# Experts in groups of four, four and two blocks of rows instead of five groups of two

## The edit

Groups become of unequal size: two, four and four blocks for the first expert, four, four and two for the others. The upward products of a four-block group have 492 columns, one bank of PSUM for each slice of hidden units (four banks in turn); the turned rows have two banks, the results two. POOL's buffers go from six to five and its read-ahead from four groups to three. The big streams of the earlier stages, no longer needed by then, are allocated where the experts' stage can reuse their room. The adds of a group wait, at each second block, for all adds before.

```diff
+SIZES = (2, 4, 4) + (4, 4, 2) * (EXPERTS - 1)
+WIDEST, K = max(SIZES), len(SIZES) // EXPERTS
-        HELD, AHEAD = 6, 4
+        HELD, AHEAD = 5, 3
+        turned, hidden_banks, result_banks = (m.bank[0], m.bank[7]), m.bank[1:5], (m.bank[5], m.bank[6])
             def name(n):
                 if n >= HELD:
-                    pool.wait_ge(added, 32 * (n - HELD + 1))
-                for i in range(2):
+                    pool.wait_ge(added, 16 * block_of(n - HELD + 1))
+                for i in range(size(n)):
...
                 pool.wait_ge(*ED("res", n))
-                if n:
-                    pool.wait_ge(added, 32 * n)
-                for i in range(2):
+                for i in range(size(n)):
+                    g = block_of(n) + i
+                    if i % 2 == 0 and g:
+                        pool.wait_ge(added, 16 * g)
                     pool.indirect_dma_start(
                         out=out[:, :], out_offset=bass.IndirectOffsetOnAxis(ap=token(n, i), axis=0),
                         in_=res[n % 2][:, i, :], in_offset=None, compute_op=ALU.add).then_inc(added, 16)
...
                 for f in range(FT):
-                    if f % 2 == 0 and begun(n, 1):
-                        pe.wait_ge(*EA(f"gelu{f + 1}", n - 1))
+                    if f >= 4:
+                        pe.wait_ge(*EA(f"gelu{f - 4}", n))
+                    elif n:
+                        pe.wait_ge(*EA(f"gelu{f + 4}", n - 1))
                     for k in range(KH):
-                        for x, w in PARTS:
-                            last = pe.matmul(m.bank[1 + f // 2][:, (f % 2) * GROUP:(f % 2 + 1) * GROUP],
+                        for x, h in PARTS:
+                            last = pe.matmul(hidden_banks[f % 4][:, 0:w], w1[h][:, k, f * P:(f + 1) * P],
+                                             xg[n % 2][x][:, k, 0:w], start=(k == 0 and (x, h) == PARTS[0]),
...
             def down(n, slot, turn):
                 yield 2
-                if begun(n, 2):
-                    pe.wait_ge(*ED("res", n - 2))
+                if n:
+                    pe.wait_ge(*ED("full", n - 1))
                 pe.wait_ge(*HD("lower3", n))
-                for i in range(2):
+                for i in range(size(n)):
```

More of the change, by code:

```diff
@@ L39 @@
 FT = HIDDEN // P
+SIZES = (2, 4, 4) + (4, 4, 2) * (EXPERTS - 1)
+WIDEST, K = max(SIZES), len(SIZES) // EXPERTS
+assert all(sum(SIZES[i:i + K]) == BLOCKS for i in range(0, len(SIZES), K))
 LN_EPS, HEAD_EPS = 1e-5, 0.00064
@@ L134, in alloc @@
     m.ident = sb("ident", [P, P])
-    m.x = sb("x_stream", [P, TILES, CH])
-    m.y = sb("y_stream", [P, TILES, CH])
     m.mod = [None, sb("mod1", [P, 6, CH])]
@@ L162, in sb @@
         return ctx.enter_context(nc.sbuf_tensor(name, shape, dt))
+    m.x = sb("x_stream", [P, TILES, CH])
+    m.y = sb("y_stream", [P, TILES, CH])
     m.mod[0] = sb("mod0", [P, 6, CH])
@@ L1629, in pair, with size, block_of, landed @@
             return [sb(f"{name}_{part}", shape, FP32R) for part in ("upper", "lower")]
+        N = EXPERTS * K
+        HELD, AHEAD = 5, 3
+        def size(n):
+            return SIZES[n]
+        def block_of(n):
+            return sum(SIZES[:n])
+        def landed(n):
+            return 16 * sum(size(u) for u in range(n % HELD, n + 1, HELD))
         w1 = pair("d_w1", [P, KH, HIDDEN])
         w2 = pair("d_w2", [P, FT, CH])
-        HELD, AHEAD = 6, 4
[L1635 to L1643, removed]
+        rows = [sb(f"d_rows{s}", [P, WIDEST, CH]) for s in range(HELD)]
+        who = [sb(f"d_who{s}", [P, WIDEST, ENTRY]) for s in range(HELD)]
+        share = sb("d_share", [ROWS, BATCH, WIDEST])
+        weight = sb("d_weight", [ROWS, WIDEST, CH])
+        full = sb("d_full", [ROWS, WIDEST, CH])
+        xg = [pair(f"d_xg{s}", [P, KH, WIDEST * ROWS]) for s in range(2)]
+        hid = sb("d_hid", [P, FT, WIDEST * ROWS])
+        hs = [pair(f"d_hid{s}", [P, FT, WIDEST * ROWS]) for s in range(2)]
+        res = [sb(f"d_res{s}", [P, WIDEST, CH]) for s in range(2)]
         PARTS = ((0, 0), (1, 0), (0, 1))
+        turned, hidden_banks, result_banks = (m.bank[0], m.bank[7]), m.bank[1:5], (m.bank[5], m.bank[6])
         who_in = [sem(f"d_who_in{s}") for s in range(HELD)]
@@ L1649, in experts @@
         passed = {e: sem(f"d_passed_{e}") for e in ("dve", "pe", "act")}
-        TD = Steps(sem("turn_dve"), "upper lower")
+        TD = Steps(sem("turn_dve"), "upper0 upper1 lower0 lower1")
         TE = Steps(sem("turn_pe"), "turned")
@@ L1657, in experts @@
         HD = Steps(sem("hidden_dve"), "lower0 lower1 lower2 lower3")
-        ED = Steps(sem("expert_dve"), "share0 share1 one0 weight0 one1 weight1 full0 full1 res")
+        ED = Steps(sem("expert_dve"), "share0 share1 one weight full res")
         EA = Steps(sem("expert_act"), "gelu0 gelu1 gelu2 gelu3 upper0 gelu4 gelu5 upper1 gelu6 gelu7 upper2 upper3")
-        EE = Steps(sem("expert_pe"), "up0 up1 up2 up3")
+        EE = Steps(sem("expert_pe"), " ".join(f"up{f}" for f in range(FT)))
         FE = Steps(sem("down_pe"), "down")
         block = ctx.enter_context(nc.Block())
[L1663 to L1671, removed]
         def halves(ap, i):
@@ L1686, in name @@
                 if n >= HELD:
-                    pool.wait_ge(added, 32 * (n - HELD + 1))
-                for i in range(2):
+                    pool.wait_ge(added, 16 * block_of(n - HELD + 1))
+                for i in range(size(n)):
+                    g = block_of(n) + i
                     pool.indirect_dma_start(
                         out=who[n % HELD][:, i, :], out_offset=None, in_=r.lists[:, :],
-                        in_offset=bass.IndirectOffsetOnAxis(ap=m.get[:, 2 * n + i:2 * n + i + 1], axis=0))\
+                        in_offset=bass.IndirectOffsetOnAxis(ap=m.get[:, g:g + 1], axis=0))\
                         .then_inc(who_in[n % HELD], 16)
@@ L1697, in fetch @@
             def fetch(n):
-                pool.wait_ge(who_in[n % HELD], 32 * (n // HELD + 1))
+                pool.wait_ge(who_in[n % HELD], landed(n))
                 if n >= HELD:
                     pool.wait_ge(*TE("turned", n - HELD))
-                for i in range(2):
+                for i in range(size(n)):
                     pool.indirect_dma_start(
@@ L1721, in _ @@
                         in_=res[n % 2][:, i, :], in_offset=None, compute_op=ALU.add).then_inc(added, 16)
-            pool.wait_ge(added, 32 * N)
+            pool.wait_ge(added, 16 * EXPERTS * BLOCKS)
         @block.sync
         def _(sp):
[L1726 to L1742, removed]
+            for e in range(1, EXPERTS):
+                sp.wait_ge(*W1D("lower1", e - 1))
+                sp.wait_ge(*EA("gelu7", e * K - 2))
+                load_w1(sp, nc, m, a, e, e % 2)
+                sp.wait_ge(*W2D("lower1", e - 1))
+                if e > 1:
+                    sp.wait_ge(*ED("res", (e - 1) * K - 1))
+                load_w2(sp, m, a, e, e % 2)
         @block.vector
@@ L1747, in split_w1 @@
                 yield 6
-                if slot % GROUPS == 0:
-                    e = expert(slot, turn)
+                if n % K == 0:
+                    e = n // K
                     for i in range(2):
@@ L1764, in turn_in @@
             def turn_in(n, slot, turn):
+                w = size(n) * ROWS
                 yield 7
@@ L1767, in turn_in @@
                 dve.sem_inc(passed["dve"], 1)
[L1768 to L1771, removed]
+                for k in range(KH):
+                    dve.tensor_copy(xg[n % 2][0][:, k, 0:w], turned[k][:, 0:w]).then_inc(TD[f"upper{k}"], 1)
+                for k in range(KH):
+                    dve.wait_ge(*TD(f"upper{k}", n))
+                    dve.tensor_tensor(xg[n % 2][1][:, k, 0:w], turned[k][:, 0:w], xg[n % 2][0][:, k, 0:w],
+                                      ALU.subtract).then_inc(TD[f"lower{k}"], 1)
             def hidden(n, slot, turn):
+                w = size(n) * ROWS
                 for j in range(4):
@@ L1778, in hidden @@
                     dve.wait_ge(*EA(f"upper{j}", n))
-                    dve.tensor_tensor(hs[slot % 2][1][:, fs, :], hid[:, fs, :], hs[slot % 2][0][:, fs, :],
+                    dve.tensor_tensor(hs[n % 2][1][:, fs, 0:w], hid[:, fs, 0:w], hs[n % 2][0][:, fs, 0:w],
                                       ALU.subtract).then_inc(HD[f"lower{j}"], 1)
@@ L1783, in result @@
                 yield 1
-                s = slot // GROUPS
-                held = who[n % HELD][0:ROWS, :, :]
+                c = size(n)
+                held = who[n % HELD][0:ROWS, 0:c, :]
                 gate = held[:, :, GATE:GATE + 1].rearrange("p i one -> p (i one)")
@@ L1788, in result @@
                 for b, side in enumerate((ALU.is_lt, ALU.is_ge)):
-                    dve.scalar_tensor_tensor(share[:, b, :], token, float(TIME), gate, side, ALU.mult)\
+                    dve.scalar_tensor_tensor(share[:, b, 0:c], token, float(TIME), gate, side, ALU.mult)\
```

(100 more changed lines are left out.)

## The program it belongs to

```python
capacity = int(np.ceil(CF * T * K / E))          # 1.2 * 4096 * 2 / 8 -> 1229 rows an expert
buf = buf.at[eidx, pos_c].add(jnp.where(keep[:, None], xk, 0.0))[:, :capacity]
h = jax.nn.gelu(jnp.einsum('ecd,edf->ecf', buf, W1) + b1[:, None, :], approximate=True)   # d 256, f 1024
ye = jnp.einsum('ecf,efd->ecd', h, W2) + b2[:, None, :]
gathered = ye[eidx, pos_c] * (gv * keep.astype(gv.dtype))[:, None]
out = jnp.sum(gathered.reshape(K, T, Dx), axis=0)
```

## Where the time went without the edit

| | |
|---|---|
| time, median of 3 | 1509.64 us (1508.1 to 1510.98) |
| profiled execution: its own time, its span | 1512.22 us, 1510.4 us |
| mean granted TensorE clock | 0.935 |
| TensorE products busy | 1284.3 us, 85% |
| VectorE busy | 1047.0 us, 69% |
| GpSimd (POOL) busy | 752.1 us, 50% |
| ScalarE busy | 646.2 us, 43% |

### Its profile

How to read it: one execution, slowest core, us unless ns; L and a number is a source line. 1 busy time by engine, 2 the same in 40 slices (tenths; PEclk the granted TensorE clock), 3 DMA queues, 4 the chain that set the end, 5 groups by cost and what they waited for, 6 DMA issues and landing times. The chain is left out here.

```text
span 1510.4 us, 33399 instructions
## 1 busy us (share of the span) xinstructions
PE 1284.3 (85%) x12579; PEld 1155.8 (77%) x12579; DVE 1047.0 (69%) x2978; ACT 646.2 (43%) x1770; POOL 752.1 (50%) x1036
## 2 busy tenths in 40 slices
PE   3589999999999668888878888639999999999996
PEld 1477777877777547777777777428999999999995
DVE  3668888888888557877877877425767667667664
ACT  0024444444444325545545544215544545445451
POOL 0034444444444334546656654564475565665652
PEclk9579999999999769999999999759999999999998
DMA  7120000000000110000101100112334334434332
GB/s 154 30 83 3 2 3 2 3 2 2 2 3 2 40 49 18 22 22 22 22 15 26 26 15 23 25 49 60 79 74 99 74 78 102 75 78 99 50 47 25
DMA packets 77340, 60.59 MB, mean 40 GB/s; under 512 B 37338, under 2 KB 71678, under 8 KB 77182
## 3 DMA queue, kind: packets, MB, share of 16 engines
q1 hardware_dynamic: 57214, 37.33, 9.6%
q0 software_dynamic: 19968, 21.14, 8.8%
HBM read 38.44 MB, written 19.99 MB: 39 GB/s over the span
## 5 line engine op out<-in xcount | busy, mean ns | idle before, releaser
L1850 ACT ACTIVATE d_hid<-bank,expert_b 128x246 f32<-128x246 f32 x320 | 131.7, 463 | 215.7 <-PE bank L1881 211.2
L1719 POOL DMA_INDIRECT out<-d_res,d_who x80 | 130.0, 1625 | 159.1 <-DVE d_res L1807 134.0
L1779 DVE TENSOR_TENSOR d_hid_lower<-d_hid,d_hid_upper 128x492 fp32r<-128x492 f32 x160 | 103.5, 675 | 126.1 <-ACT d_hid_upper L1842 126.1
L1881 PE MATMUL bank<-d_xg_upper,d_w_upper 128*128 128x246 f32 x640 | 180.4, 282 | 8.7 <-DVE d_xg_lower L1770 5.2
L1899 PE MATMUL bank<-d_w_upper,d_hid_upper 128*123 128x256 f32 x640 | 183.0, 286 | 0.0
L1881 PE MATMUL bank<-d_xg_lower,d_w_upper 128*128 128x246 f32 x640 | 180.1, 281 | 0.0
L1899 PE MATMUL bank<-d_w_lower,d_hid_upper 128*123 128x256 f32 x640 | 179.9, 281 | 0.0
L1881 PE MATMUL bank<-d_xg_upper,d_w_lower 128*128 128x246 f32 x640 | 179.7, 281 | 0.0
L1899 PE MATMUL bank<-d_w_upper,d_hid_lower 128*123 128x256 f32 x640 | 179.2, 280 | 0.0
L582 POOL TENSOR_TENSOR a_xf<-a_xf,a_hT 128x256 f32<-128x256 f32 x128 | 86.5, 697 | 122.1 <-DVE a_xf L643 122.1
L599 POOL TENSOR_TENSOR a_kq<-a_kq,a_tot 128x128 f32<-128x128 f32 x192 | 88.9, 475 | 94.8 <-PE bank L841 94.3
(11 more groups left out here) (293 smaller groups left out, 3496.8 us busy)
## 6 DMA issues: line engine op xcount, KB each, us to landing
expert_w<-in_L_ffn_W SPq DMA_DIRECT2D x16, 1024.0 KB, 5.3
x_stream<-in_L_attn_query SPq DMA_DIRECT2D x64, 64.0 KB, 2.3
out<-b_x SPq DMA_DIRECT2D x64, 64.0 KB, 4.6
normed<-y_stream SPq DMA_DIRECT2D x64, 64.0 KB
wmod<-in_L_wmod SPq DMA_DIRECT2D x2, 1536.0 KB, 8.3
d_who<-lists,get POOLq DMA_INDIRECT x80, 2.5
d_rows<-normed,d_who POOLq DMA_INDIRECT x80, 2.8
out<-d_res,d_who POOLq DMA_INDIRECT x80
```

The costliest lines, as they stand in the source:

```text
L1719: pool.indirect_dma_start(out=out[:, :], out_offset=bass.IndirectOffsetOnAxis(ap=token(n, i), axis=0), in_=res[n % 2][:, i, :], in_offset= ...
L1779: dve.tensor_tensor(hs[slot % 2][1][:, fs, :], hid[:, fs, :], hs[slot % 2][0][:, fs, :], ALU.subtract).then_inc(HD[f"lower{j}"], 1)
L1850: act.activation(hid[:, f, :], m.bank[1 + j][:, (f % 2) * GROUP:(f % 2 + 1) * GROUP], ACT.Gelu_apprx_tanh, bias=m.b1[s][:, f:f + 1]).then_ ...
L1881: last = pe.matmul(m.bank[1 + f // 2][:, (f % 2) * GROUP:(f % 2 + 1) * GROUP], w1[w][:, k, f * P:(f + 1) * P], xg[slot % 2][x][:, k * GROU ...
```

## Measured

Change in run time: +21.8%.

The kernel after takes 1838.44 us (median of 4 runs, 1837.05 to 1841.36), the kernel before 1508.87 us: 1.2182 times as long (95% interval 1.2159 to 1.2206), 330 us slower. Of the kernel of the last experiment one execution in five took 6675.59 us; it is left out of the ratio given there.

The account below looks back on a forecast made before the run. TensorE bounds the experts' stage before; after, a closed loop through POOL's read-ahead does. Start 1035 us, 21 rounds 650, last products 34 and tail 22 give 1741; slow clock adds 40: 1780 us predicted, range 1730 to 1815.

Parts of the forecast that it names:

- The direction and the loop: Experts' stage: a closed loop from downward products through POOL's rows to the next makes it slower by 270 us; slower 0.95.
- The length of the loop for ten blocks: Experts' stage, one expert: products, result, adds, names, rows, landing and turns take 93 us against about 59 before.
- the slow clock: TensorE after idling in the experts' stage: some 2 us a round on the downward products, adding 40 us.
- The two last terms: In the loop: product end to first add, 8.4 us for ten blocks; landing of the rows, 2.75 us a group.
- The sum: Experts' stage: 21 rounds take 650 us, plus 40 us for the slow clock; 690 forecast.
- The start: Start of the experts' stage: first downward products at 1035 us.
- The gain: Upward products on TensorE: 768 of 1,920 removed at some 0.012 us fixed each, about 9 us.
- The rival: POOL, waiting 3.04 us in an 11.6 us round, lands rows in time; TensorE stays dense, 1500 us; faster 0.04.

Follow-up runs that it names:

- the last experiment: The kernel after with six buffers and a read-ahead of four groups put back, groups still wide: 1515.59 us, 1.005 times the kernel before.

## Afterwards

### Why it became slower, and why the forecast was too low

**The main cause is POOL's read-ahead, cut from four groups to three along with the widening, not the wide groups.** POOL issues in order: names of a group to come, rows of another, then the adds of a group, for whose result it waits. TensorE, also in order, turns the newest group before the downward products of an older one. With four groups ahead the rows that a round turns were issued after the result of the round before last; with three, after that of the last round. Then downward products, result, adds, names, rows, landing and turns form a loop one round long, with only the upward products beside it. TensorE's wait for rows rose from 3.7 to 289 us. With the read-ahead alone put back to four the kernel took 1545.1 us instead of 1838.4: 293 of 330 us. In the kernel before, the same cut alone made 1886 us of 1510. With the buffers put back too, six instead of five, it took 1515.6 us, 30 less: with five, POOL waited 67 us before its names for adds just issued. What is left, 8 us or 0.32 to 0.68% more than before, is the price of everything else in the change together: wide groups, pairs of adds, moved buffers.

Point by point:

- *The direction and the loop*: forecast slower by 270 us, through this loop. Direction and loop were right; it was 330 us, and 1838 us lies above the forecast range of 1730 to 1815.
- *The length of the loop for ten blocks*, 93 us and 6 us more for the slow clock: measured 106 us (1402.58 to 1508.59). The parts, each summed over three rounds: turns and downward products 36.5 us forecast with the clock's share, 36.7 measured; adds, names and rows on POOL 46.3 and 45.7; end of the products to the first add 8.4 and 12.9; landing of the rows 8.3 and 10.7. **The two last terms failed: they were too small.** Both were priced from rounds within an expert, and the round in which the weights change costs more in both. Both costs could already be read in the trace of the kernel before.
- *What the first of them missed*: in the round in which an expert begins, VectorE cuts that expert's downward weights before it does the result of the group before, so the add came 6.9 us after the products instead of 1.8 (inside an expert the 3.3 us estimated for four blocks were 3.0). In the kernel before the same group's add also comes 7 us after its products, but there the loop spans two rounds, and all of TensorE's waits for rows come to 3.7 us. With the order of the two exchanged the add followed after 1.8 us, and the kernel took 1814 us, 24 less.
- *What the second missed*: in that same round the rows are fetched while two megabytes of weights come in (290 GB/s), and land in 5.2 us instead of 2.7. With VectorE's result moved ahead of the cut it was 6.7 us. In the kernel before, a read issued together with one megabyte of weights landed in 6.0 us. That the weights are the reason was not tried.
- *The sum*: over all 21 rounds the late adds make 34 us (seven rounds) and the slow landings 11 us (five rounds). The 21 rounds took 739 us instead of the 690 forecast. The start adds 7 us (first downward products at 1042.5 instead of the forecast 1035): the stage began 3.5 us later than before, and the second group's upward products ran partly at half clock. That makes 53 of the 58 us between the forecast and the result.
- *The slow clock*: forecast some 2 us a round, all of it on the downward products. In three rounds these took 31.8 us where dense ones take 28.5, and the turns 4.9 instead of 2.1: 6.1 us in three. The sum is as forecast, but nearly half of it lies in the turns, to which the forecast gave nothing; that the two errors cancel is luck. The granted clock was 0.50 over 1435 to 1440, idle but for the last 0.75 us, 0.62 over the next 5 us and 1.00 after that. The Trainium skill, in "TensorE: Matmul & The Clock Gate", section "What's actually happening", tells of two states, 1.2 GHz when idle and 2.4 GHz when busy; the rows agree with both.
- *The gain*, about 9 us for 768 products fewer: it could not be seen, since the upward products are off the loop. Where TensorE is dense (read-ahead and buffers put back) 48 products of 492 columns took 10.72 us against two times 5.53 us, 0.34 us a group, 5 to 6 us over 16 groups. That is some 60% of the forecast, which took the part of a product's time that is not columns as fixed: the wide product's spacing is 0.223 us, 18 ns over the 0.205 us of its columns, where the narrow one has 12 ns over 0.103. The Trainium skill, "TensorE: Matmul & The Clock Gate", section "Back-to-back issue gap", gives for an isolated product at the full clock its columns / 2.4 ns and 2.5 more, 207.5 ns for 492 columns as an estimate. For a stream of weight loads and products the same section has 131 ns at 512 columns. This kernel runs such a stream and took 223 ns a product, above both, and the measurement decides.
- *The rival*, that POOL's slack of 3 us a round would cover the shorter read-ahead and the time be 1500 us: wrong; TensorE waited 289 us for rows. That slack was measured in a loop two rounds long; cut to one round, the loop is longer than the round's products.

Open is which part of the rest of the change costs the last 8 us. The profiled executions with and without it show 7.7 us more at the start of the stage, 4.6 at its end and 8.2 less between, but not why. Open is also whether a later weight load would bring the landing back to 2.7 us; neither was tried alone.

### What to carry to other kernels

A read-ahead is counted in items, so when the items grow it is tempting to cut the number; but what it buys is how many rounds a loop through an in-order engine may take. Write down that loop (what a fetch waits for, and what waits for the fetch), give it its length in us, and hold it against the round's work times the number of rounds it spans, for the widest item and for the round with the extra work (here the change of weights). What that round costs may already stand in the trace of the kernel before, where the loop still had room for it. A number of buffers equal to the read-ahead plus one makes the refill wait for the item just finished.

### What the runs showed of the hardware

In the kernel after an indirect DMA that adds into memory occupied POOL 1.6 us, but landed 3.6 to 4.2 us after the start of its issue (two of 80 in 5.8 and 7.4). So two pairs of adds, the second waiting for the first, leave POOL idle 2.4 to 3.0 us between them. A plain indirect read of 128 rows occupied 0.95 us and landed in 2.7. Beside a weight load it landed in 4.5 to 6.8 us: ten reads in the kernel after, ten with the result moved ahead, two in the kernel before. The kernels wait for the landing of earlier adds and not for their issue. This agrees with the Trainium skill, "DMA: Bandwidth & Descriptors", section "Rules for kernel authors", by which nothing holds the bytes between the read and the write of an accumulating DMA; no run here left that wait out.
